# Mixing products of a graph-transformer block: one ScalarE pass per bank pair, a plain VectorE product, and one chunk's row work moved

**Profiler page.** The page is one execution under the profiler, slowest core; times in us unless marked ns, Lnnn a source line. Parts: engine busy times, 40 slices in busy tenths (PEclk is TensorE's granted clock), DMA queues, the critical chain, the costliest instruction groups (busy, mean ns, idle before and its releaser), DMA issues.

```text
span 1265.9 us, 20018 instructions
## 1 busy us (share of the span) xinstructions
PE 1191.6 (94%) x7793; PEld 1154.6 (91%) x7793; DVE 749.5 (59%) x1545; ACT 491.9 (39%) x761; POOL 166.4 (13%) x229
## 2 busy tenths in 40 slices
PE   5899989988999899989999879999999999999997
PEld 4788878988999899989999879999999999999997
DVE  6788875987677655456432467622662266236753
ACT  5222213256745746213113137512651265126500
POOL 2012222632211200232101110000000000000000
PEclk9899989998999899989999989999999999999998
DMA  7224344653523531732214424223222322232211
GB/s 180 74 76 117 84 98 129 173 150 118 140 75 84 133 95 39 241 102 76 75 46 144 145 76 122 66 75 88 76 64 75 88 76 64 77 86 76 63 38 61
DMA packets 142699, 122.34 MB, mean 97 GB/s; under 512 B 12240, under 2 KB 133204, under 8 KB 142610
## 3 DMA queue, kind: packets, MB, share of 16 engines
q1 hardware_dynamic: 125980, 79.60, 22.1%
q0 software_dynamic: 16304, 41.14, 11.9%
q10 hardware_dynamic: 326, 0.37, 0.1%
HBM read 107.39 MB, written 13.57 MB: 96 GB/s over the span
## 4 chain that ended last, share of the span: by engine, by line
PE 79%; DVE 10%; DMA 4%; ACT 3%; issue 2%; POOL 1%; DVEq 0%; SPq 0%; ACTq 0%
PE ps L900 51%; PE ps L911 16%; PE ps L994 7%; PE ps L1028 2%; DMA w_raw<-in_L_mix_w_proj_dram 2%; DVE w_lo L1449 1%; DVE junk L1533 1%; DVE prob L1514 1%; DVE oh_s L1577 1%; PE ps L923 1%; DMA a_bc<-in_L_gnn_a_dst_dram 1%; DMA as_row<-as_scr 1%; DMA x_tm<-in_x_dram 1%; DVE f_lo L1549 1%; PE ps L1086 1%
## 5 line engine op out<-in xcount | busy, mean ns | idle before, releaser
L900 PE MATMUL ps<-f_hi,w_hi 128*128 128x314 f32 x1008 | 248.1, 316 | 21.8 <-DVE f_lo L1549 9.4
L900 PE MATMUL ps<-f_lo,w_hi 128*128 128x314 f32 x1008 | 243.3, 311 | 0.0
L900 PE MATMUL ps<-f_hi,w_lo 128*128 128x314 f32 x1008 | 243.1, 311 | 0.0
L900 PEld LDWEIGHTS ps<-f_hi,w_hi 128*128 128x128 f32 x1008 | 176.4, 194 | 25.4 <-issue 12.2
L1449 DVE TENSOR_TENSOR w_lo<-w_raw,w_hi 128x768 fp32r<-128x768 f32 x185 | 178.4, 990 | 34.3 <-ACT w_hi L1211 33.8
L911 PE MATMUL ps<-w_hi,f_hi 128*125 128x384 f32 x540 | 187.8, 348 | 7.0 <-DVE w_lo L1449 4.9
L911 PE MATMUL ps<-w_lo,f_hi 128*125 128x384 f32 x540 | 184.0, 341 | 0.0
L911 PE MATMUL ps<-w_hi,f_lo 128*125 128x384 f32 x540 | 183.7, 340 | 0.0
L900 PEld LDWEIGHTS ps<-f_lo,w_hi 128*128 128x128 f32 x1008 | 175.7, 193 | 0.0
L900 PEld LDWEIGHTS ps<-f_hi,w_lo 128*128 128x128 f32 x1008 | 174.8, 192 | 0.0
L1402 ACT ACTIVATE w_hi<-w_raw 128x768 fp32r<-128x768 f32 x90 | 73.7, 841 | 167.8 <-PE ps L900 167.8
(11 more groups left out here) (250 smaller groups left out, 1513.5 us busy)
## 6 DMA issues: line engine op xcount, KB each, us to landing
w_raw<-in_L_ffn_proj_w_dram SPq DMA_DIRECT2D x48, 384.0 KB, 3.4
w_raw<-in_L_ffn_fc_w_dram SPq DMA_DIRECT2D x47, 384.0 KB, 3.6
w_raw<-in_L_ffn_W_w_dram SPq DMA_DIRECT2D x24, 384.0 KB, 3.8
rows<-mz_scr POOLq DMA_DIRECT2D x24, 312.5 KB, 5.5
w_raw<-in_L_gnn_W_dram SPq DMA_DIRECT2D x18, 384.0 KB, 3.7
w_raw<-in_L_mix_w_qkv_dram SPq DMA_DIRECT2D x18, 384.0 KB, 6.0
w_raw<-in_L_gnn_W_out_dram SPq DMA_DIRECT2D x18, 384.0 KB, 4.3
h_scr<-h_st POOLq DMA_DIRECT2D x30, 188.5 KB, 5.2
```

Source lines behind the costliest of these rows:

```text
L900: ins = pe.matmul(ps[:, b + o:b + o + HT], w, x[:, k, c0:c0 + HT], start=(k == 0 and i == 0), stop=(k == nk - 1 and i == 2))
```

**Timings so far.**

| | us |
|---|---|
| median of three runs | 1268.84 |
| lowest and highest run | 1268.67 and 1271.42 |
| the profiled execution's own time | 1267.67 |
| its span in the trace | 1265.9 |
| PE busy | 1191.6 (94% of the span) |
| DVE busy | 749.5 (59%) |
| ACT busy | 491.9 (39%) |
| POOL busy | 166.4 (13%) |
| PE busy from 257 to 262 us | 0.55 of 5.00 |
| ACT idle ahead of its first softmax pass at 256.70 us, until the rows had landed | 11.44 |
| ACT's copy of q of chunk 2, after those passes | starts at 259.82 |

**Computes.**

```python
xn = layernorm(x)                       # 625 x 768
qkv = xn @ w_qkv                        # q, k, v: 625 x 64 for each of 12 heads
q, k = q / norm(q), k / norm(k)         # norm over the 625 nodes, for each feature
D_inv = 1 / (N + q * k.sum(nodes))      # as an einsum: sum(q) * sum(k) for each feature
attn = q * kT * D_inv
y = (v * kT) * attn
out = y @ w_proj + b_proj
# graph attention, 3 layers x 4 heads: softmax over a node's edges, then alpha @ h
```

**Patch.** Each q and k bank pair is freed by the copy; the square reads the copy in SBUF, writes a scratch tile over the expert biases' place, and counts up a semaphore of its own, on which POOL waits. The v product is multiplied by the unscaled k and no longer waits for POOL's factors; the factor 1/norm(k) is multiplied into the chunk's one factor instead, by one more POOL operation. In the step of chunk 2's q, ACT takes the copy and the square ahead of the softmax parts. The last four operations of chunk 3 on DVE are moved to the step agg 2, ahead of that head's sums.

```diff
--- before.py
+++ after.py
@@ -263,6 +263,7 @@
              ("wo", 0, 0, 1): (8,), ("wo", 0, 0, 3): (9,), ("agg", 5): (10,), ("wo", 0, 1, 2): (11,)}
 AS_ROW_AT = {2: (8, 9), 4: (10, 11)}
 SUMS_FIRST = {(4, 2): 7}
+MIXED_AT = {2: 3}
 MIX_AT = {1: 3, 4: 4, 10: 5}
 Y_AT = {1: 3, 6: 4, 11: 5}
 
@@ -370,6 +371,7 @@
     lo_row = small("lo_row", [3, 2])
     ln_scale = small("ln_scale", [128, KC])
     ln_bias = small("ln_bias", [128, KC])
+    FCB = o[0]
     fcb_all = small("fcb_all", [128, 2 * QC * NE])
     pb_all = small("pb_all", [128, KC * NE])
     fcb = small("fcb", [128, 4 * QC])
@@ -412,6 +414,7 @@
     y_hi = take("y_hi", [128, TP], F32R)
     y_lo = take("y_lo", [128, TP], F32R)
     junk = take("junk", [125, 2, N], BF16)
+    junk_a = at("junk_a", [128, TP], BF16, FCB)
 
     o[0] = B
     a_bc = take("a_bc", [125, 2, 2, D])
@@ -509,7 +512,7 @@
         sm_up, sm_min, sm_exp, p_ready, p_used = (sem("sm_up"), sem("sm_min"), sem("sm_exp"), sem("p_ready"),
                                                    sem("p_used"))
         rden_ready, agg_freed = sem("rden_ready"), sem("agg_freed")
-        mix_rr, y_ready, y_stored = sem("mix_rr"), sem("y_ready"), sem("y_stored")
+        mix_summed, mix_rr, y_ready, y_stored = sem("mix_summed"), sem("mix_rr"), sem("y_ready"), sem("y_stored")
         y_loaded, xr_loaded, xr_ready = sem("y_loaded"), sem("xr_loaded"), sem("xr_ready")
         late_loaded = sem("late_loaded")
         sc_sub, sc_exp, eblk_ready = sem("sc_sub"), sem("sc_exp"), sem("eblk_ready")
@@ -743,13 +746,14 @@
 
             def mix_factors(f):
 
-                wait_freed(pool, ("mix", f, 1))
+                pool.wait_ge(mix_summed, 2 * f + 2)
                 chain.link(pool.tensor_tensor(mix_r[:, :], mix_sum[:, 1:4:2], neg_half[:, 0:2], ALU.pow))
                 chain.link(pool.tensor_tensor(mix_t[:, 0:2], mix_sum[:, 0:4:2], mix_r[:, :], ALU.mult))
                 chain.link(pool.tensor_tensor(mix_t[:, 2:3], mix_t[:, 0:1], mix_t[:, 1:2], ALU.mult))
                 chain.link(pool.tensor_scalar(mix_t[:, 3:4], mix_t[:, 2:3], float(N), None, ALU.add))
                 chain.link(pool.tensor_tensor(mix_t[:, 4:5], mix_t[:, 3:4], neg_one[:, :], ALU.pow))
                 chain.link(pool.tensor_tensor(mix_t[:, 5:6], mix_r[:, 0:1], mix_r[:, 1:2], ALU.mult))
+                chain.link(pool.tensor_tensor(mix_t[:, 5:6], mix_t[:, 5:6], mix_r[:, 1:2], ALU.mult))
                 pool.tensor_tensor(mix_c[:, :], mix_t[:, 4:5], mix_t[:, 5:6], ALU.mult).then_inc(mix_rr, 1)
 
             def store_y(f):
@@ -1260,12 +1264,16 @@
 
             relus = [0]
             hs = 0
-            for si, (kind, name, args, n0, job) in enumerate(STEPS):
-                for part in SOFT[si]:
+            def softmax_parts(parts):
+                for part in parts:
                     if part in "as":
                         softmax_start()
                     if part in "fs":
                         softmax_finish()
+
+            for si, (kind, name, args, n0, job) in enumerate(STEPS):
+                if si != FIRST_MIX + 1:
+                    softmax_parts(SOFT[si])
                 if kind in "FTH":
 
                     pump(pump_at(kind, name, args, n0))
@@ -1327,8 +1335,12 @@
                                 act.wait_ge(q, 16 * (2 * NT * L // 3))
                             act.wait_ge(hs_summed, 2 * NT * L)
                         v = halves(b)
-                        chain.link(act.activation(two(dst[:, :]), v, ACT.Identity, accum_out=mix_sum[:, 2 * part:2 * part + 1]))
-                        free(act.activation(v, v, ACT.Square, accum_out=mix_sum[:, 2 * part + 1:2 * part + 2]), job)
+                        free(act.activation(two(dst[:, :]), v, ACT.Identity, accum_out=mix_sum[:, 2 * part:2 * part + 1]), job)
+                        wait_freed(act, job)
+                        act.activation(junk_a[:, :], dst[:, :], ACT.Square, accum_out=mix_sum[:, 2 * part + 1:2 * part + 2]
+                                       ).then_inc(mix_summed, 1)
+                        if si == FIRST_MIX + 1:
+                            softmax_parts(SOFT[si])
                 elif name == "gT":
                     layer, pr, c = args
                     k = 3 * pr + c
@@ -1583,6 +1595,17 @@
                 chain.link(dve.tensor_scalar(den[:, :], ps[0:TT, AGG:AGG + 256 * NT].rearrange("p (d c) -> p d c", d=NT)[:, :, GC],
                                              1e-16, None, ALU.add))
                 dve.reciprocal(rden[:, :], den[:, :]).then_inc(rden_ready, 1)
+
+            def mixed_rows(f):
+                dve.wait_ge(mix_rr, f + 1)
+                chain.link(dve.scalar_tensor_tensor(out=k_fm[:, :], in0=q_fm[:, :], scalar=mix_c[:, :], in1=k_fm[:, :],
+                                                    op0=ALU.mult, op1=ALU.mult))
+                wait_freed(dve, ("mix", f, 2))
+                chain.link(dve.tensor_tensor(t_fm[:, :], t_fm[:, :], k_fm[:, :], ALU.mult))
+                if f:
+                    dve.wait_ge(y_stored, 32 * f)
+                chain.link(dve.tensor_copy(y_hi[:, :], t_fm[:, :]))
+                dve.tensor_tensor(y_lo[:, :], t_fm[:, :], y_hi[:, :].bitcast(F32), ALU.subtract).then_inc(y_ready, 1)
 
             def mask_of(j):
                 wait_freed(dve, ("count", j))
@@ -1714,21 +1737,16 @@
                     f, part = args
                     if part == 2:
 
-                        dve.wait_ge(mix_rr, f + 1)
+                        wait_freed(dve, ("mix", f, 1))
                         wait_filled(dve, job)
-                        free(dve.scalar_tensor_tensor(out=two(t_fm[:, :]), in0=two(k_fm[:, :]), scalar=mix_r[:, 1:2],
-                                                      in1=halves(b), op0=ALU.mult, op1=ALU.mult), job)
+                        free(dve.tensor_tensor(two(t_fm[:, :]), two(k_fm[:, :]), halves(b), ALU.mult), job)
                         if (f, part) in SUMS_FIRST:
                             head_sums(SUMS_FIRST[f, part])
-                        chain.link(dve.scalar_tensor_tensor(out=k_fm[:, :], in0=q_fm[:, :], scalar=mix_c[:, :], in1=k_fm[:, :],
-                                                            op0=ALU.mult, op1=ALU.mult))
-                        wait_freed(dve, job)
-                        chain.link(dve.tensor_tensor(t_fm[:, :], t_fm[:, :], k_fm[:, :], ALU.mult))
-                        if f:
-                            dve.wait_ge(y_stored, 32 * f)
-                        chain.link(dve.tensor_copy(y_hi[:, :], t_fm[:, :]))
-                        dve.tensor_tensor(y_lo[:, :], t_fm[:, :], y_hi[:, :].bitcast(F32), ALU.subtract).then_inc(y_ready, 1)
+                        if f not in MIXED_AT.values():
+                            mixed_rows(f)
                 elif name == "agg":
+                    if args[0] in MIXED_AT:
+                        mixed_rows(MIXED_AT[args[0]])
                     if args[0] not in SUMS_FIRST.values():
                         head_sums(args[0])
                 elif name == "wo":
```

**Effect.** New time over old: 0.9969, so close to no change.

| | before | after |
|---|---|---|
| median of 16 runs, us | 1270.2 | 1265.3 |
| lowest and highest run, us | 1266.6, 1273.02 | 1264.19, 1270.28 |
| the profiled execution's own time, us | 1267.67 | 1265.08 |
| span of the profiled execution, us | 1265.9 | 1263.3 |
| DVE / ACT / POOL busy, us | 749.5 / 491.9 / 166.4 | 749.2 / 492.3 / 168.5 |

The ratio of after to before is 0.9969, with a 95% interval of 0.9958 to 0.9979: the kernel is 0.31% faster, about 3.9 us of 1270.2, with an interval of 2.7 to 5.3 us. The means of the 16 runs differ by the same 3.9 us; the medians differ by 4.9 us.

The account below looks back on a forecast made before the run. PE was taken to bound the mixing stage, so only PE waits that go count. Terms 2.7 (putting off) + 1 (clock) + 1.6 (square) gave about 5.3 us: 1263.5 us, range 1259.5 to 1267.0.

Parts of the forecast that it names:

- Early release of the banks: Mixing stage: bank waits of 4.6 and 1.5 us go; most is given back, PE gains some 1.7 us at agg 0.
- The low clock that was to move: PE's low clock of 262 to 267 us, around agg 0's start, only moves.
- maxima that wait for a transfer: Agg 0's second probability tile, made at 265.88 to 266.7 us, is behind maxima waiting until 261.45; the change moves none of it.
- Putting off the four operations: Chunk 3's DVE operations, 301.29 to 304.28 us, move to agg 2; about 2.7 us gained, counting what was gained earlier.
- The clock behind the shorter wait: The agg behind the relu_t wait, which ran at 0.76, may keep its clock up: perhaps 1 us.
- The square's pass: PE's two waits on ACT's square, 4.0 us in all, end one pass sooner, about 0.8 us each: 1.6 us.
- The way to a slower kernel: Chunk 3's late rows and extra POOL operation delay y stores and loads; later heads' softmax holds PE: about 1272 us.

**Why the prediction held in direction and range, and which of its steps missed.**

The forecast was 1263.5 us in a range of 1259.5 to 1267.0, a gain of 5.3 us from 1268.84; the median measured is 1265.3 us and the gain about 3.9 us (2.7 to 5.3). The main cause of it is that four VectorE operations of the mixing part's chunk 3, 2.99 us of its queue, no longer stand ahead of a softmax pass that ScalarE's next work, and through it TensorE, waits for. In the traces ScalarE's pass relu_t, which releases a bank, started at 303.53 and not at 305.81 us, and TensorE's wait for it fell from 3.91 to 1.58 us. With only these operations put off in the kernel before, the ratio to it was 0.9977 (0.9964 to 0.9991) and the mixing stage, from the scores' transpose near 210 us to TensorE's wait near 510 us, took 300.50 us, as in the changed kernel (300.44); with the rest of the change and these operations in their old place the ratio was 0.9996 (0.9983 to 1.0009) and the stage took 304.22 us (304.16 before). Whether the rest of the change adds something of the order of 1 us, these runs cannot tell.

- **Early release of the banks, forecast as mostly given back.** Right, and more was given back than was forecast. The waits of 4.6 and 1.5 us for banks went or shrank to 0.4. The cause named for the first, ScalarE's softmax parts ahead of q's copy, is shown: with these parts ahead again the wait was 5.3 us. The agg (a head's sum over neighbours, 50 matmuls) that follows then waited 4.4 us for a probability tile, and its end came about 1.0 us earlier, where 1.7 was forecast. The low clock that was to move did so: it was 0.76 from 261.0 to 268.2 us before; after, it was 1.00 up to 263.04 us and 0.80 from 267.4 to 275.9 us. At the next transposes that wait for VectorE only 0.34 us was left. The cause is wider than the one named, which was maxima that wait for a transfer: with those maxima moved behind, the agg's wait fell to 1.1 us, the wait for VectorE's v product rose from 1.2 to 3.1 us and the next agg got a wait of 0.9 us, and the time did not change (1265.92 us). VectorE came to that product at 300.62 us, against 300.50 before, whatever TensorE had gained.
- **Putting off the four operations, forecast as 2.7 us.** Right: the transposes that wait for relu_t came 2.67 us earlier into the stage, 0.34 of them gained earlier and 2.33 from their wait, which fell from 3.91 to 1.58 us. With the putting off alone they came 2.43 us earlier. The operations now run during the agg behind, from 310.51 to 313.50 us, where VectorE waited 5.46 us for TensorE before.
- **The clock behind the shorter wait, forecast as 1 us.** Mis-sized, and then partly undone. Before, TensorE had been busy 1.66 of the 6 us from 301 to 307; the granted clock was 0.56 over the next 5.4 us, so mostly at the lower of its levels (1.2 and 2.4 GHz), and the agg took 10.67 us. After, with the shorter wait, it was 1.00 and the agg took 8.34 us: 2.33 us gained. How much of this the shorter wait brings is not fixed by one trace: with the four operations back in their place the wait was 3.91 us again and the agg took 9.39 us, by which the gain would be 1.05 us. But the agg near 336 us, at the full clock before, took 10.02 us with a granted clock of 0.64 over its first 4.8 us: 1.68 us lost. The Trainium skill, "TensorE: Matmul & The Clock Gate", part 1, says that a monitor sets this clock by how busy the engine has lately been; the first agg agrees. For the second, TensorE had been busy 3.19 of the 5.70 us ahead of it before and 3.14 of 5.60 after, and the clocks differ all the same. It took 9.86 us also where its waits were the old ones, 1.27 and 1.23 us, and 10.02 us in all four traced kernels with the early release, so why it falls into the low clock is open.
- **The square's pass, forecast as 1.6 us at two waits of 4.0 us in all.** Wrong: it gave nothing. The bank is released a pass sooner, so of three groups of transposes near 335 us the second waits 0.45 and not 1.27 us; but ScalarE still does copy and square before the relu_t that the third waits for, and this one now waits 2.08 and not 1.24 us. The sums of the two waits are 2.53 us after and 2.51 before. At the other place, near 420 us, they are 4.02 and 3.99 us.
- **ScalarE's new order around chunk 2's q.** With the softmax parts first again the kernel took 1265.23 us, as the changed one: it is worth nothing that these runs measure.
- **The way to a slower kernel, late y stores that hold later heads.** It did not come: y of chunk 3 was sent at 314.16 us, against 313.70 before, the next rows' loads at 315.28 against 314.83, and no agg of a later head waits.

In sum, the forecast of 2.7 + 1 + 1.6 became 2.67 at the transposes and, by the clock of their few matmuls, 3.13 at the start of the agg; then + 2.33 - 1.68, which leaves 3.78 us and 3.72 at the end of the stage. That the total fell inside the range is in part luck: the 1.6 us that did not come is missing from it, and of the clock's gain of 2.33 and loss of 1.68 us, neither forecast at its size, 0.65 is left, which happens to lie near the 1 us forecast.

The Trainium skill says in "TensorE: Matmul & The Clock Gate", under "Architectural detail: the array is 16× 32×32, not 1× 128×128", that ScalarE's and VectorE's queues are strictly first in, first out. The traces agree: a softmax pass of VectorE, whose input ScalarE had made by 300.08 us, stood behind chunk 3's four operations from 301.29 to 304.28 us.

**What to carry to other kernels.**

A wait that goes is worth what is left of it at the next point where the engine meets a queue that did not get faster; follow the engine to that point before adding the wait to the sum: here 6.1 us of waits went or shrank to 0.4, and 0.34 us was left some 40 us later. Look for operations whose result is wanted late and which stand in an in-order queue ahead of one that is wanted now: here putting off 2.99 us of them gave 0.9977 by itself, against 0.9969 for the whole change, with overlapping intervals. When a buffer is released a pass earlier and the same passes still precede the next result, the wait moves one product on and its length stays.

**What the runs showed that was not expected.**

- Like waits are followed by unlike clocks. Behind a wait of 3.91 us at the same place the agg took 10.67 us in one kernel and 9.39 us in another; behind 1.27 and 1.24 us an agg ran at the full clock before, and behind 1.27 and 1.23 us one took 9.86 us. So a trace of one execution does not settle what a wait costs in clock.
- The square takes ScalarE longer from SBUF than in place in PSUM: 0.73 against 0.68 us. The Trainium skill, "VectorE: DVE Perf Modes", under "The TRN2 errata", gives ScalarE a larger fixed cost for SBUF than for PSUM sources; the traces agree in the order, with 0.05 us, though the output moved too, from float32 in PSUM to bfloat16 in SBUF, so that no run here shows the source's share alone. On VectorE the v product took 0.80 us without the factor and 0.87 us with it.
